# A four-layer graph network on one core: each of four state copies waits for the last product that reads its own bank

### What does this kernel compute?

```python
out = jax.nn.relu(n_feat @ lin0_w.T + lin0_b)
h = out
w_e = (eh @ en2_w.T + en2_b).reshape(-1, D, D)
for _ in range(STEPS):                                  # STEPS = 6
    msg = jnp.einsum('ei,eio->eo', out[src], w_e)
    agg = jax.ops.segment_sum(msg, dst, num_segments=n_nodes) + conv_bias
    m = jax.nn.relu(agg)
    h = _gru_cell(m, h, gru_wih, gru_whh, gru_bih, gru_bhh)
    out = h
```

### What was edited?

`copies4` is split into `copy_quarter`. Copy t for block i waits for product 12 + t of block i - 1, where all four waited for product 15. In the five passes with a GRU cell copy 0 is also moved ahead of `gru_sum` in TensorE's program; the other three stay behind it. In the first pass the four copies stay together. No instruction of arithmetic is added or taken away.

```diff
             def copies4(q, i):
 
-                pe.wait_ge(sig["hs"][S_], q.n("hs", S_, i) + 1 + CREDIT)
-                pe.wait_ge(sig["pr"][S_], q.n("pr", S_, i, -1) + 1 + CREDIT)
                 for t in range(T):
-                    mm(fit(copied4[t], i), mats[t * D:t * D + D, MATS.index("copies"), :], h[S_][t * D:t * D + D, col(i)],
-                       start=True, stop=True).then_inc(sig["hrm"][S_], 1)
+                    copy_quarter(q, i, t)
+
+            def copy_quarter(q, i, t):
+
+                if t == 0:
+                    pe.wait_ge(sig["hs"][S_], q.n("hs", S_, i) + 1 + CREDIT)
+                if i:
+                    pe.wait_ge(sig["pr"][S_], q.n("pr", S_, i - 1, PAIRS - T + t) + 1 + CREDIT)
+                elif t == 0:
+                    pe.wait_ge(sig["pr"][S_], q.n("pr", S_, i, -1) + 1 + CREDIT)
+                mm(fit(copied4[t], i), mats[t * D:t * D + D, MATS.index("copies"), :], h[S_][t * D:t * D + D, col(i)],
+                   start=True, stop=True).then_inc(sig["hrm"][S_], 1)
...
                     edge_sums4(q, i, 2)
                     if more:
+                        copy_quarter(q, i + 1, 0)
                         gru_sum(q, D_, i + 1)
-                        copies4(q, i + 1)
+                        for t in range(1, T):
+                            copy_quarter(q, i + 1, t)
                     edge_sums4(q, i, 3)
```

### What does the profiler show before the change?

How to read it: one execution, slowest core, us unless ns; L and a number is a source line. 1 busy time by engine, 2 the same in 40 slices (tenths; PEclk the granted TensorE clock), 3 DMA queues, 4 the chain that set the end, 5 groups by cost and what they waited for, 6 DMA issues and landing times.

```text
span 7413.1 us, 70951 instructions
## 1 busy us (share of the span) xinstructions
PE 5529.2 (75%) x21045; PEld 2544.4 (34%) x21045; DVE 4496.8 (61%) x6673; ACT 2478.7 (33%) x4074; POOL 3539.8 (48%) x3814
## 2 busy tenths in 40 slices
PE   1896898444568867787878787866766787999998
PEld 0343443222223322323232323233444433444443
DVE  5465333113455678796979697963566545666666
ACT  1564333211123321221212121223321245666665
POOL 3777774567655554554546363636107566500000
PEclk9997888765557877898989898977888888999999
DMA  5001555322346589797969796951100001000000
GB/s 171 11 11 39 194 211 196 95 81 85 97 125 169 145 287 353 246 334 234 335 238 332 237 335 235 333 182 38 35 19 13 20 13 28 24 21 24 21 21 21
DMA packets 572066, 1039.69 MB, mean 140 GB/s; under 512 B 112302, under 2 KB 306499, under 8 KB 570788
## 3 DMA queue, kind: packets, MB, share of 16 engines
q1 hardware_dynamic: 458724, 976.22, 37.9%
q0 software_dynamic: 112960, 58.94, 4.4%
HBM read 828.11 MB, written 222.61 MB: 142 GB/s over the span
## 4 chain that ended last, share of the span: by engine, by line
PE 36%; DVE 22%; issue 16%; POOL 15%; DMA 6%; ACT 5%; SPq 1%; DVEq 0%; POOLq 0%; ACTq 0%
POOL gathered L891 11%; DVE ring L2210 6%; PE ps L1411 5%; PE ps L1043 4%; PE ps L1193 2%; POOL pair_slot L940 2%; PE ps L1194 2%; PE ps L1198 2%; DVE blocks L2210 2%; POOL edge_rows L1025 2%; PE ps L1105 1%; PE ps L1534 1%; DVE scan L2141 1%; PE ps L1166 1%; DMA table<-w 1%
## 5 line engine op out<-in xcount | busy, mean ns | idle before, releaser
L891 POOL DMA_INDIRECT gathered<-table,idx_slot x2156 | 2093.7, 971 | 975.9 <-issue 548.3
L2210 DVE TENSOR_TENSOR ring<-ring,ps 128x1024 f32<-128x1024 f32 (+2 forms) x808 | 838.5, 1077 | 84.6 <-PE ps L1094 60.9
L1043 PE MATMUL ps<-mats,gathered 128*128 128x128 f32 x1029 | 205.3, 339 | 593.4 <-DMA gathered<-table,idx_slot 553.6
L1105 PE MATMUL ps<-ring,mats 128*32 128x512 f32 (+2 forms) x3232 | 522.4, 613 | 149.4 <-DVE ring L2210 102.6
L883 POOL COPY idx_slot<-idx_row 128x16 int32<-128x16 int32 (+2 forms) x154 | 32.6, 212 | 1079.1 <-SPq L596 1042.8
L2277 DVE SCALAR_TENSOR_TENSOR x_block<-ps,bias,blocks 128x512 f32<-128x512 f32 x300 | 224.6, 749 | 369.7 <-PE ps L1198 369.5
L1198 PE MATMUL ps<-ring,wts 128*128 128x512 f32 x600 | 344.5, 658 | 126.7 <-ACT blocks L1782 126.5
L1043 PEld LDWEIGHTS ps<-mats,gathered 128*128 128x128 f32 x1029 | 137.1, 168 | 735.6 <-DMA gathered<-table,idx_slot 587.7
L1411 PE MATMUL ps<-w,en 128*128 128x512 f32 (+2 forms) x896 | 384.1, 590 | 0.0
L1193 PE MATMUL ps<-ring,wts 128*128 128x512 f32 x600 | 332.3, 636 | 39.8 <-ACT ring L1796 31.1
L2493 DVE TENSOR_SCALAR ring<-ps,en2b 128x512 f32<-128x512 f32 (+2 forms) x224 | 153.2, 684 | 312.8 <-PE ps L1411 312.4
(11 more groups left out here) (319 smaller groups left out, 12786.1 us busy)
## 6 DMA issues: line engine op xcount, KB each, us to landing
ring<-net SPq DMA_DIRECT2D x634, 512.0 KB
blocks<-net SPq DMA_DIRECT2D x212, 512.0 KB
net<-ring SPq DMA_DIRECT2D x176, 512.0 KB
en<-net SPq DMA_DIRECT2D x105, 512.0 KB
ring_end<-net SPq DMA_DIRECT2D x105, 512.0 KB
gathered<-table,idx_slot POOLq DMA_INDIRECT x2352
table<-w SPq DMA_DIRECT2D x143, 256.0 KB, 2.8
ring<-net SPq DMA_DIRECT2D x114, 256.0 KB
```

The costliest lines, as they stand in the source:

```text
L891: pool.indirect_dma_start(dests(k), None, rows, bass.IndirectOffsetOnAxis(ap=dst[:, k:k + 1], axis=0)).then_inc(done, 16)
L1043: last = nc.tensor.transpose(dst[:, k * P:k * P + P], src[:, k * P:k * P + P], mat["ident"])
L1105: last = mm(message[t * D:t * D + D, 0:wd(i)], adders[2 * m + c], ring[slot][:, c * wd(i):(c + 1) * wd(i)], start=(m == 0 and c == 0), sto ...
L2210: v.tensor_tensor(pair, pair, state, ALU.mult).then_inc(sig["pr"][S_], 1)
```

### What were the times without the change?

| | before |
|---|---|
| median of three runs | 7390.52 us (7389.99 to 7393.18) |
| the profiled execution, its own time | 7414.89 us |
| its span in the trace | 7413.1 us |
| TensorE matmul busy | 5529.2 us, 75% |
| VectorE busy | 4496.8 us, 61% |
| GpSimd busy | 3539.8 us, 48% |
| ScalarE busy | 2478.7 us, 33% |
| message products (L2210) | 1344 instructions from 2628.1 to 4911.3 us |

### What happened to the run time?

The kernel needs nearly the same time, 0.36% less.

The changed kernel took 7376.53 us in the median of ten runs (7365.26 to 7382.74); the kernel before 7396.01 us (7389.99 to 7408.7) in ten, of which the three of the table above are the first; the other seven have a median of 7400.8 us. The ratio is 0.9964 (95% interval 0.9956 to 0.9972), a fall of 21 to 33 us. Its profiled execution took 7376.07 us, its span is 7374.3 us.

What follows compares the result with a forecast made beforehand. VectorE was taken to bound the five GRU passes, busy 24.55 of a block's 26.00 us. Fifty boundaries at 0.4 to 0.5 us gave about 23 us, the first pass perhaps 2: 7365 us, range 7338 to 7378.

Steps and rivals of the forecast that it cites:

- The size: Whole kernel: 0.4 to 0.5 us gained per full block, about 23 us over 50 boundaries, giving 7365 us.
- The copies run side by side: TensorE at a block boundary: four copies take 1.14 us, one full product 1.02, so one copy ends hardly sooner than four.
- The scan's new start: Full-block boundary: scan starts near 3.2 us after the last product, not 3.62, with a new wait of about 1.0 us.
- Copies 0 to 2 under the last products: GRU-pass block boundary: copies 0 to 2 run under the last products, so VectorE's 1.35 us wait goes.
- The transfers of the GRU passes: Matrix transfers, 0.92 busy at 334 GB/s, can't come faster; VectorE waits for them instead, about 7396 us; within 0.2%: chance 0.18.
- The first pass: First message pass: about nothing expected, perhaps 2 us, as its DMA engines are 0.99 busy at 356 GB/s.
- The ends of the passes: Ten full-block boundaries a pass gain 0.4 to 0.5 us each; nothing at the narrow block, whose scan already waits 2.38 us.

### Why the prediction held in its sum and failed in two of its steps

The main cause of the measured fall: at a boundary between two full blocks of a GRU pass VectorE had stood still for 1.35 us, waiting for four state copies (TensorE matmuls whose results VectorE's products read) that all waited for the block's last product. With a wait of its own for each copy that stop is gone, but 0.91 us of another comes in its place: the segmented scan, two products further on, waits for TensorE's last sums over the block's products (the edge sums), and these stand behind copy 3, the one copy that still waits for the last product. A block falls from 26.00 to 25.57 us, and the five GRU passes together from 1910.0 to 1883.2 us in the two traces. These 26.8 us lie within the measured fall of 21 to 33 us (ratio 0.9964).

- **The size.** The prediction was 7365 us, 25 us below the 7390.5 us known then, with a range of 7338 to 7378 us. The changed kernel came out at 7376.5 us, 1.5 us inside the upper end, and four of its ten runs took 7378 us or more. The fall was forecast well; the base was low, as seven more runs of the kernel before had a median of 7400.8 us. That the time still fell into the range is in part luck. Forecast for a full block was a gain of 0.4 to 0.5 us; it was 0.43.
- **The copies run side by side.** This step, from four copies in 1.14 us against one matmul over the whole array in 1.02, held: in the changed kernel one copy alone takes 1.12 us, and with copy 3 moved away two take 1.13. That fits the Trainium skill, "TensorE: Matmul & The Clock Gate", Part 3 (Packing small matmuls), by which small matmuls in different row groups of the array run at the same time.
- **The scan's new start.** Forecast was 3.2 us after the last product and a wait of about 1.0 us; the trace has 3.18 us and 0.91 to 0.92 us. The forecast laid it to copy 3, and that held too: the edge sums start 1.11 us after the last product, and with copy 0 put back among the other copies, so that it takes no place of its own in TensorE's queue, they start at 1.10 and a block stays at 25.57 us.
- **Copies 0 to 2 under the last products: a step that failed.** Only copy 0 ran there. Copies 1 and 2 start 0.22 us before the last product ends, because TensorE is full ahead of them: the third group of edge sums (1.85 us from its start to the next matmul), copy 0 alone (1.05) and the GRU sum (1.06) follow each other without a gap. Splitting the copies had filled TensorE's idle time of 1.23 us with one more place in its queue. VectorE's wait for the copies went all the same, as its first product needs copy 0 alone and the second starts 1.05 us after the last one's end, when copy 1 is there. In the changed kernel this second delay is hidden, as copies 1 and 2 are through 0.27 us before copy 3. It shows when copy 3 is moved behind the edge sums: the scan still waited 0.65 us and a block took 25.30 us. With copies 0 to 2 together as well the scan's wait vanished, a block took 24.74 us and the kernel 0.9906 of before.
- **The transfers of the GRU passes.** That they couldn't come faster was the prediction's strongest way to no gain. They weren't the limit of a full block: with half of the bytes it stayed at 25.57 us, and with the scan moved one product later the same transfers rose from 331 to 355 GB/s, a block fell to 24.56 us and the kernel to 0.9887 of before.
- **The first pass: a step that failed.** Little was expected of it because its DMA engines were 0.99 busy at 356 GB/s. It did gain little, 3.6 us, and its length scatters by 6.5 us over kernels (407.8 to 414.3 us), so no gain is shown. But the reason given was wrong: with half of the matrix bytes transferred the DMA share fell to 0.68 and the pass took 407.8 us, where the changed kernel took 408.0. Its copies wait for something else. ScalarE's rows of the changed kernel, for the state of the next block (L2025):

```profile
2746.70 0.69 ACT L2025 ACTIVATE h<-ps,bias 128x512 f32<-128x512 f32 x1 [10.51 <-PE ps L1584]
...
2804.20 0.69 ACT L2025 ACTIVATE h<-ps,bias 128x512 f32<-128x512 f32 x1 [11.45 <-PE ps L1584]
```

and TensorE's rows of the same stretch:

```profile
2747.45 1.42 PE L1102 MATMUL ps<-h,mats 32*128 32x512 f32 x8
...
2804.95 1.14 PE L1102 MATMUL ps<-h,mats 32*128 32x512 f32 x8
```

  Each of these two sets of copies starts 0.06 us after the activation that writes its state (2746.70 + 0.69 = 2747.39; 2804.20 + 0.69 = 2804.89), and so do most of the pass's 14 sets; the latest starts 0.27 us after it. A copy that waits for its state gains nothing from an earlier bank. In the kernel before, only six of the 14 sets started on the last product (0.14 to 0.15 us after it), and 0.46 to 0.53 us after their state; by these figures the earlier banks could give the copies about 2.5 us in the whole pass, an estimate. What else sets the length of that pass stays open.
- **The ends of the passes.** The prediction counted ten boundaries at 0.4 to 0.5 us each in a pass. Between the scans of full blocks nine steps in each pass gained 0.43 us, 19 us over five passes; the tenth boundary lies among the narrow first blocks. The remaining 7 to 8 us came in those and at the end of the passes, where single steps scatter by 2 us and more either way; no cause was shown for them. At the boundary to the last, narrow block, where nothing was forecast, the step was 25.56 to 26.16 us before and 23.82 to 26.06 after, and in four of five passes the scan's wait there grew from 1.8 to 2.4 us to 3.2 to 3.8 us.

### What carries over to other kernels?

When a wait is taken away, follow the next instructions of the same engine to the first that needs something new, and count when that will be there: here the scan stood two products further on, and 0.91 of the 1.35 us came back. Where operations run side by side in one engine, giving each a start of its own can cost a place in the queue; start early the ones that fit, keep them together, and put what isn't needed soon behind what is. A wait can have a second cause just behind the first: here moving one copy gained 0.27 us, putting another back gained nothing, and both together gained 0.83 us a block. A busy share near 1 isn't yet the limit: halving that work shows whether it is.

### What did the runs show of the hardware?

The DMA engines were 0.97 to 1.00 busy at 355 to 356 GB/s in the middle of the first pass of the changed kernel (2700 to 2900 us), and yet half of the matrix bytes from the fourth block on, at 207 to 214 GB/s, left the pass at the same length (407.8 us beside 408.0). The Trainium skill, "DMA: Bandwidth & Descriptors", section Specifications, gives about 358 GB/s as the limit of HBM for a core; the trace's 356 GB/s lies just under it and agrees.

Four copies that read 32 partitions each took 1.14 us together and one took 1.12 us by itself, so a copy started alone costs TensorE as much as all four.
